# Graph attention on one core: one-hot masks built by ACT, exponentials kept in PSUM as well, the border scan fed from PSUM

### What is the reference?

```python
q = (h @ Wq + bq).reshape(n, HD, HEADS) * scaling
k = (h @ Wk + bk).reshape(n, HD, HEADS)
v = (h @ Wv + bv).reshape(n, HD, HEADS)
s = jnp.einsum('edh,edh->eh', q[rows], k[cols])
m = jax.ops.segment_max(s, rows, num_segments=n)
e = jnp.exp(s - m[rows])
z = jax.ops.segment_sum(e, rows, num_segments=n)
attn = e / z[rows]
out = jax.ops.segment_sum(attn[:, None, :] * v[cols], rows, num_segments=n)
return out.reshape(n, -1) @ Wo + bo
```

### What does the change do?

- `one_hots` moves from DVE to ACT, as the transposed matrix is already made: 14 activations for the distances, each with a column of `local` as its bias, and one ReLU over the block. PE waits for it by a new semaphore, `hot_got`, ahead of the first half of `add_tiles`.
- ACT writes the exponentials twice: into the `kv` rows as before, and into a free part of the PSUM bank `small_ps`, ordered by head and then column (`e_ps`). `weigh` reads the second copy. The fading factor is taken ahead of both.
- `list_out` and `ends_max` go. The list transposes write every other element of `list_ps`, and the scan reads them there.
- The transposed one-hot and `starts` get two buffers. The broadcast list is stored by column instead of by partition, so that `turned` reads it contiguously; it waits for the expansion of one block earlier than before.
- PE's order: expand 0 of the next block goes ahead of both halves of `add_tiles`, and the list transposes go ahead of expand 1. ACT's order: `turned`, exponentials, run starts, one-hots, sums.
- `low_local`, a table of `collect`, is computed at the start of `collect` instead of in `project`.

The diff, cut to its core:

```diff
                     nc.vector.tensor_scalar(first_row[:, :], dst_rows[:, 0:1], float(N), None, ALU.min
                                             ).then_inc(first_got, 1)
                     dve.wait_ge(first_got, 1)
-                    nc.vector.tensor_scalar(local_row[:, :], dst_rows[:, :], first_row[:, 0:1], None, ALU.subtract
-                                            ).then_inc(rows_got, 1)
+                    nc.vector.tensor_scalar(local_row[:, :].rearrange("s (t p) -> s p t", t=B),
+                                            dst_rows[:, :].rearrange("s (p t) -> s p t", t=B), first_row[:, 0:1], None,
+                                            ALU.subtract).then_inc(rows_got, 1)
...
-            then(nc.vector.tensor_tensor(low_local[:, :, :], dst_f[:, :, :],
-                                         low_first[:, :].unsqueeze(2).broadcast_to(wide), ALU.subtract))
...
-        onehotT = sb("onehotT", [P, B, P], F32R)
+        onehotT = [sb(f"onehotT{u}", [P, B, P], F32R) for u in range(2)]
...
-        list_ps = small_ps[0:H, 0:2 * P].rearrange("h (j p) -> h j p", j=2)
+        list_ps = small_ps[0:H, 0:2 * P]
         back_ps = small_ps[:, 256:272].rearrange("p (j h) -> p j h", j=2)
         drop_ps = small_ps[0:1, 288:288 + H]
+        e_ps = small_ps[:, 304:304 + H * B].rearrange("p (h t) -> p h t", h=H)
...
             def borders(i):
                 v = i % 2
                 dve.wait_ge(flags_in[v], 16 * (i // 2 + 1))
-                dve.wait_ge(list_got, i + 1)
-                ends = ends_max[:, :, :].rearrange("h p j -> h (p j)")
-                nc.vector.tensor_tensor_scan(list_fwd[:, v, :], list_flags[v][:, 0:2 * P], ends,
+                dve.wait_ge(list_put, i + 1)
+                nc.vector.tensor_tensor_scan(list_fwd[:, v, :], list_flags[v][:, 0:2 * P], list_ps,
                                              list_fwd[:, 1 - v, 2 * P - 1:2 * P], ALU.add, ALU.max).then_inc(lfwd_got, 1)
...
-            def one_hots(i):
-                wide = [P, B, P]
-                wait(dve, agg_done, i - 1)
-                nc.vector.tensor_tensor(onehot[i % 2][:, :, :], iota_row[:, :].unsqueeze(1).broadcast_to(wide),
-                                        local[:, i, :].unsqueeze(2).broadcast_to(wide), ALU.is_equal)
-
             def weigh(i):
                 u = i % RING
                 dve.wait_ge(exp_got, i + 1)
                 for part in HALVES:
                     rows = slice(part[0], part[-1] + 1)
                     v = kv[u][:, rows, D:2 * D].rearrange("p t (d h) -> p t d h", h=H)
-                    e = kv[u][:, rows, 2 * D:ROW].unsqueeze(2).broadcast_to([P, len(part), HD, H])
+                    e = e_ps[:, :, rows].rearrange("p h t -> p t h").unsqueeze(2).broadcast_to([P, len(part), HD, H])
                     nc.vector.tensor_tensor(v, v, e, ALU.mult).then_inc(ev_got, 1)
...
         def _(act):
-            def distances(i):
+            def turned(i):
                 v = i % 2
                 act.wait_ge(wide_in[v], 16 * (i // 2 + 1))
                 nc.scalar.activation(local_wide[v][:, :], local_wide[v][:, :], ACT.Abs, bias=minus_row[:, 0:1],
                                      scale=1.0).then_inc(wide_got, 1)
-
-            def turned(i):
                 act.wait_ge(wide_got, i + 1)
-                wait(act, qe_put, len(QG) * i)
-                nc.scalar.activation(onehotT[:, :, :], local_wide[i % 2][:, :].rearrange("n (p t) -> n t p", t=B), ACT.Relu,
+                wait(act, qe_put, len(QG) * (i - 1))
+                nc.scalar.activation(onehotT[v][:, :, :], local_wide[v][:, :].rearrange("n (t p) -> n t p", t=B), ACT.Relu,
                                      bias=one[:, 0:1], scale=-1.0).then_inc(oT_got, 1)
+
+            def exponentials(i):
+                act.wait_ge(arg_got, i + 1)
+                nc.scalar.activation(fade[:, :], drop_ps, ACT.Exp).then_inc(fade_got, 1)
+                nc.scalar.activation(kv[i % RING][:, :, 2 * D:ROW].rearrange("p t h -> p h t"), arg[:, :, :],
+                                     ACT.Exp)
+                nc.scalar.activation(e_ps, arg[:, :, :], ACT.Exp).then_inc(exp_got, 1)
+
+            def one_hots(i):
+                v = i % 2
+                for t in range(B):
+                    last = nc.scalar.activation(onehot[v][:, t, :], iota_row[:, :], ACT.Abs,
+                                                bias=local[:, i, t:t + 1], scale=-1.0)
+                last.then_inc(dist_got, 1)
+                act.wait_ge(dist_got, i + 1)
+                nc.scalar.activation(onehot[v][:, :, :], onehot[v][:, :, :], ACT.Relu, bias=one[:, 0:1],
+                                     scale=-1.0).then_inc(hot_got, 1)
+
+            def run_starts(i):
+                nc.scalar.copy(starts[i % 2][:, 0:H * B].rearrange("p (h t) -> p h t", h=H),
+                               new_run[:, i:i + 1, :].broadcast_to([P, H, B])).then_inc(starts_got, 1)
...
-            def list_out(i):
-                act.wait_ge(list_put, i + 1)
-                nc.scalar.copy(ends_max[:, :, :].rearrange("h p j -> h j p"), list_ps).then_inc(list_got, 1)
-
-            def exponentials(i):
-                act.wait_ge(arg_got, i + 1)
-                nc.scalar.activation(kv[i % RING][:, :, 2 * D:ROW].rearrange("p t h -> p h t"), arg[:, :, :],
-                                     ACT.Exp).then_inc(exp_got, 1)
-                nc.scalar.activation(fade[:, :], drop_ps, ACT.Exp).then_inc(fade_got, 1)
-
-            def run_starts(i):
-                nc.scalar.copy(starts[:, 0:H * B].rearrange("p (h t) -> p h t", h=H),
-                               new_run[:, i:i + 1, :].broadcast_to([P, H, B])).then_inc(starts_got, 1)
-
             act.wait_ge(tables_set, TABLES)
-            distances(0)
             turned(0)
+            run_starts(0)
             for i in range(BLOCKS + 1):
-                if i > 0:
-                    list_out(i - 1)
-                if i > 1:
-                    take_sums(i - 2)
-                if i < BLOCKS:
-                    run_starts(i)
                 if i < LAST:
-                    distances(i + 1)
+                    turned(i + 1)
                 if i > 0:
                     exponentials(i - 1)
                 if i < LAST:
-                    turned(i + 1)
-            take_sums(LAST)
+                    run_starts(i + 1)
+                if i < BLOCKS:
+                    one_hots(i)
+                if i > 0:
+                    take_sums(i - 1)
...
-                if g >= 2 or i == 1:
-                    pe.wait_ge(prod_got, len(QG) * i + g - 1)
+                if g != 1 or i == 1:
+                    wait(pe, prod_got, len(QG) * i + g - 1)
...
             def add_tiles(i, half):
                 u = i % RING
+                if half == 0:
+                    pe.wait_ge(hot_got, i + 1)
                 pe.wait_ge(ev_got, 2 * i + half + 1)
...
             def list_transposes(i):
                 pe.wait_ge(run_got, i + 1)
                 runs = run_max[:, :].rearrange("p (h t) -> p h t", h=H)
-                nc.tensor.transpose(list_ps[:, 0, :], runs[:, :, 0], ident[:, :])
-                nc.tensor.transpose(list_ps[:, 1, :], runs[:, :, B - 1], ident[:, :]).then_inc(list_put, 1)
+                nc.tensor.transpose(list_ps[:, 0::2], runs[:, :, 0], ident[:, :])
+                nc.tensor.transpose(list_ps[:, 1::2], runs[:, :, B - 1], ident[:, :]).then_inc(list_put, 1)
...
             expand_q(0, 0)
             expand_q(0, 1)
             for i in range(BLOCKS + 1):
-                if i > 0:
-                    list_transposes(i - 1)
                 if i < BLOCKS:
                     expand_q(i, 2)
                 if i > 0:
@@ -879,12 +871,13 @@
                     expand_q(i, 3)
                 if i > 1:
                     take_carry(i - 2)
-                if i > 0:
-                    add_tiles(i - 1, 0)
                 if i < LAST:
                     expand_q(i + 1, 0)
                 if i > 0:
+                    add_tiles(i - 1, 0)
                     add_tiles(i - 1, 1)
+                if i < BLOCKS:
+                    list_transposes(i)
                 if i < LAST:
                     expand_q(i + 1, 1)
...
+            nc.vector.tensor_tensor(below[:, :], base[:, :], low_base[:, :], ALU.subtract).then_inc(below_got, 1)
+            dve.wait_ge(below_got, 1)
+            nc.vector.tensor_tensor(low_local[:, :, :], local[:, :, :],
+                                    below[:, :].unsqueeze(2).broadcast_to([P, BLOCKS, B]), ALU.add
+                                    ).then_inc(low_local_got, 1)
+            dve.wait_ge(low_local_got, 1)
```

More of the change, by code:

```diff
@@ L126, in build @@
         low_base = keep("low_base", [P, BLOCKS], I32)
-        low_local = keep("low_local", [P, BLOCKS, B], F32)
         low_shift = keep("low_shift", [P, BLOCKS], F32)
@@ L134, in build @@
                 iota_row, iota_col, eps, src_idx, msg_idx, weight, local, new_run, not_first, not_last, base,
```

(23 more changed lines are left out.)

12 lines of the change are left out of this document (6 added, 6 removed).

### What does the profiler show before the change?

How to read it: one execution, slowest core, us unless ns; L and a number is a source line. 1 busy time by engine, 2 the same in 40 slices (tenths; PEclk the granted TensorE clock), 3 DMA queues, 4 the chain that set the end, 5 groups by cost and what they waited for, 6 DMA issues and landing times. The chain is left out here.

```text
span 6572.0 us, 59965 instructions
## 1 busy us (share of the span) xinstructions
PE 4359.8 (66%) x18753; PEld 3442.9 (52%) x18753; DVE 3524.9 (54%) x6896; ACT 1700.1 (26%) x2824; POOL 3754.4 (57%) x3736
## 2 busy tenths in 40 slices
PE   4746666666666666666899999994554554555454
PEld 3534554545545455454688888883443443444443
DVE  4767878788787887877444444442222222222222
ACT  2422222232222322222455555550000000000000
POOL 1337777777777777775000000006777777777776
PEclk9977777777777777777899999997777777777777
DMA  7557666666666666665444444444444444444443
GB/s 136 201 148 213 206 203 207 203 209 203 202 207 205 208 202 203 207 203 159 165 191 190 191 190 191 190 189 129 119 119 121 119 119 120 119 119 121 118 119 109
DMA packets 449774, 1112.88 MB, mean 169 GB/s; under 512 B 137450, under 2 KB 214674, under 8 KB 424368
## 3 DMA queue, kind: packets, MB, share of 16 engines
q0 software_dynamic: 238816, 733.40, 38.2%
q1 hardware_dynamic: 149848, 372.23, 15.1%
q10 hardware_dynamic: 60792, 3.40, 1.1%
HBM read 806.43 MB, written 302.24 MB: 169 GB/s over the span
## 5 line engine op out<-in xcount | busy, mean ns | idle before, releaser
L654 POOL DMA_INDIRECT kvg<-kv_rows,src_idx x1666 | 1945.1, 1168 | 708.0 <-issue 467.4
L1271 POOL DMA_INDIRECT msg_in<-msg_rows,msg_idx x1666 | 1590.0, 954 | 556.8 <-issue 507.5
L1327 PE MATMUL sum_ps_c<-msg_in,hot 128*128 128x256 f32 x3332 | 1009.4, 475 | 1053.5 <-DMA msg_in<-msg_rows,msg_idx 1053.5
L841 PE MATMUL sum_ps<-kvg,onehot 128*128 128x264 f32 x3332 | 1052.4, 482 | 658.1 <-DVE kvg L738 658.1
L1327 PEld LDWEIGHTS sum_ps_c<-msg_in,hot 128*128 128x128 f32 x3332 | 809.8, 247 | 1253.2 <-issue 1097.9
L841 PEld LDWEIGHTS sum_ps<-kvg,onehot 128*128 128x128 f32 x3332 | 794.9, 245 | 918.3 <-DVE kvg L738 745.3
L1289 DVE SCALAR_TENSOR_TENSOR result<-sums_c,x_in 128x256 f32<-128x256 f32 x119 | 50.8, 427 | 1599.0 <-ACT sums_c L1315 1599.0
L966 POOL DMA_DIRECT2D agg<-agg_rows x98 | 52.8, 539 | 1168.8 <-DVE x L1019 1168.8
L1176 PE MATMUL big_ps<-w_hi,h_hi 128*128 128x512 f32 x1568 | 661.7, 422 | 0.0
L832 PE MATMUL qe_ps<-q_win,onehotT 128*128 128x256 f32 x3332 | 549.0, 307 | 119.2 <-DVE kvg L677 78.0
L1176 PE MATMUL big_ps<-w_hi,h_lo 128*128 128x512 f32 x1568 | 621.9, 397 | 0.0
(11 more groups left out here) (184 smaller groups left out, 5295.2 us busy)
## 6 DMA issues: line engine op xcount, KB each, us to landing
msg_rows<-msg SPq DMA_DIRECT2D x196, 1024.0 KB, 4.1
local_wide<-local_rows SPq DMA_DIRECT2D x119, 448.0 KB, 4.9
q_win<-q_rows SPq DMA_DIRECT2D x119, 256.0 KB, 4.8
kvg<-kv_rows,src_idx POOLq DMA_INDIRECT x1666, 3.8
msg_in<-msg_rows,msg_idx POOLq DMA_INDIRECT x1666, 2.8
kv_rows<-kv POOLq DMA_DIRECT2D x98, 256.0 KB, 2.4
q_rows<-q POOLq DMA_DIRECT2D x98, 256.0 KB, 2.6
agg_rows<-sums SPq DMA_DIRECT2D x119, 132.0 KB, 3.5
```

The costliest lines, as they stand in the source:

```text
L654: pool.indirect_dma_start(out=kv[u][:, t, 0:2 * D], out_offset=None, in_=kv_rows, in_offset=bass.IndirectOffsetOnAxis(ap=src_idx[:, i, t:t ...
L841: last = nc.tensor.matmul(sum_ps[:, :], onehot[i % 2][:, t, :], kv[u][:, t, D:ROW], start=t == 0, stop=t == B - 1 and i == 0)
L1271: pool.indirect_dma_start(out=msg[u][:, t, :], out_offset=None, in_=msg_rows, in_offset=bass.IndirectOffsetOnAxis(ap=msg_idx[:, i, t:t + 1 ...
L1327: last = nc.tensor.matmul(sum_ps[u][:, :], hot[u][:, t, :], msg[u][:, t, :], start=t == 0, stop=t == B - 1 and isinstance(i, int) and i == 0)
```

### How fast was the old version?

| | |
|---|---|
| time, median of 3 runs | 6568.67 us |
| profiled execution: its time / its span | 6573.69 us / 6572.0 us |
| busy share of the span: PE, DVE, ACT, POOL | 66%, 54%, 26%, 57% |
| `attend`, first gather to last copy of sums | 458.2 to 3126.0 us |
| `collect`, first to last gather | 4458.7 to 6555.3 us |

### What was expected?

DVE and POOL were both taken as tied to 22.2 us a block in `attend`; with POOL then setting 17.85, 118 x (22.205 - 17.85) = 514 us off 6573.69 gives 6060, less 5.0 for the median: 6055, range 6010 to 6215.

### What happened to the run time?

Change in run time: -8.2%.

The changed kernel takes **6037.18 us** (median of 4 runs, 6025.54 to 6039.51) against 6569.41 for the kernel before (median of 4), a ratio of 0.918 with a 95% interval of 0.917 to 0.920. The prediction was 6055, with 6010 to 6215. The profiled execution is the fastest of the four: time 6025.54, span 6024.0.

What follows compares the result with a forecast made beforehand.

Steps and rivals of the forecast that it cites:

- DVE's work: In `attend`, what DVE needs a block once the one-hot, the border wait and the wait before the first product go: 16.17 us.
- POOL's 14 gathers: In `attend`, POOL's need a block: 17.63 us for 14 gathers at 1.259 and 0.2 of remaining holds, 17.85 us.
- The held gathers: In `attend`, a gather cannot begin its work while DVE reads two SBUF operands; holds of 3.1 us a block before.
- third rival: In `attend`, `weigh` still holds gathers and only the one-hot's hold is freed: 19.4 us a block, 6238; chance 0.03.
- The stepped PSUM read: `weigh` reading PSUM at a step of 14, taken as free; first rival: SBUF's price, 2.71 us a block, 6178; chance 0.25.
- The cover: Time hiding ACT's work ahead of `weigh`: 0.3 us at the list scan and another 0.8 by products 2 and 3.
- the border wait: DVE's wait for the list from PE before the border scan: from 3.9 us a block to between 0 and 1.9.
- second rival: PE's first half of the sum stays at the lower clock: DVE's loop 18.0 to 18.5 us, 6072 to 6131; chance 0.13.
- POOL's pace: The forecast itself: POOL's gathers set the block in `attend` at 17.85 us, range 6013 to 6080; chance 0.55.
- The slower rival: From `weigh` to the list, PE at the lower clock for the whole block: 22.7 us, 6628; chance 0.03.
- five signs: Gathers at 0.95 throughout, POOL never waiting on PE, 17.9 us between reductions, DVE waiting for gathers, `weigh` at 2.3 and 1.75.

### Why was the prediction right, and where it was not?

- **The time.** 6055 against 6037: the profiled execution saved 548 where 514 was forecast. 118 x (22.205 - 17.61) = 542 of it is the block, and most of the rest lies in `collect`. The median is 12 us above the profiled execution.
- **DVE's work** was put at 16.17 us. With every wait gone the block is 16.03. Right.
- **POOL's 14 gathers** were put at 17.63 and 0.2 of holds. They take 17.57, holds included: `collect`'s 1.259 was a little high, and the 0.2 is not there. These two make 33 us over 118 blocks; 28 of them came, because the block is 17.61 and not 17.57.
- **The held gathers.** That the gather waits while DVE reads two SBUF operands, and no longer waits when one is in PSUM, holds in every kernel with either form: where `weigh` reads PSUM and DVE builds no one-hots, no gather is longer than 1.39 us, and with `weigh` from SBUF the longest takes 3.00, so the third rival (held gathers) is out. The price of `weigh` in the changed kernel was 2.0 us, not the 1.4 of one block; in the kernel before it was 1.3.
- **The stepped PSUM read** was taken as nothing, with a chance of 0.25 against it: it is nothing, and a price like L422's is SBUF's.
- **ACT** needs 4.2 us for the 14 distances in a block, not 5.6, as they start 0.30 apart though each lasts 0.386; the ReLU takes the 1.79 forecast. The cover held: DVE waited for the exponentials once, 0.7 us. DMA is busy at 0.83, for 0.85.
- **The step that failed** is the border wait: "I take the lower end", and from it "That is above DVE's 16.2, so POOL sets the pace". The wait stayed at 1.45 us on the mean, because the sum still starts at the lower clock after shorter pauses. DVE's loop is 17.6 to 17.8, not 16.2. This is the second rival's mechanism, a little below its 18.0 to 18.5. POOL's pace was put close to the truth (17.85 for 17.57), but it does not set the time by itself, and the prediction had no case in which both hold. So the time came out as forecast partly by luck: two limits lie within 0.2 us a block of each other. The slower rival needed the lower clock for the whole block; the mean is 0.86. The trace showed it at once: of the five signs named, "DVE waiting for gathers" was missing (4.1 us in all).

What stays open: why the changed kernel's list wait moves up and down over some five blocks, whose only visible partner is the granted clock, and why four different kernels (old order, one-hots on DVE, one-hots alone in the kernel before, the kernel before with fourteen products) meet at 20.5 us a block.

### What carries over to other kernels?

When an engine issues without a pause and another still waits in every block, look for two limits of the same length: take away each alone, and then both, since alone neither shows. Ask of every PE wait what clock the work behind it gets: order PE's work so that its idle time does not collect ahead of the critical products, or fill it with products that compute nothing. And count leave-one-out prices with care: here the four parts cost 231, 331, 333 and 70 us when taken out, 965 together, of a gain of 532.

### What did the runs show of the chip that was not expected?

Work that computes nothing made three kernels faster: fourteen idle products a block took 199 us off the kernel before and 321 off the old order, and nine took 206 off the kernel with 12 gathers. The changed kernel, which POOL's gathers hold at 17.6 us a block as well, gained nothing from nine. The Trainium skill, "TensorE: Matmul & The Clock Gate", Part 1, says that the low clock is the resting state and that activity lifts it; the granted clock of 1.00 in place of 0.85 in the kernels with 12 gathers agrees.

DVE reads single fp32 elements at a step of 14 out of PSUM at the dense rate (2278 ns for 2048, where dense in SBUF takes 2287), and pays 0.68 ns more for each in SBUF (3682).
